# A four-layer graph kernel: the first block in four pieces, and the constants issued later

**Profiler page.** The page is one execution under the profiler, slowest core; times in us unless marked ns, Lnnn a source line. Parts: engine busy times, 40 slices in busy tenths (PEclk is TensorE's granted clock), DMA queues, the critical chain, the costliest instruction groups (busy, mean ns, idle before and its releaser), DMA issues.

```text
span 1779.8 us, 19127 instructions
## 1 busy us (share of the span) xinstructions
PE 1754.0 (99%) x7664; PEld 1385.8 (78%) x7664; DVE 1181.2 (66%) x1186; ACT 892.3 (50%) x1112; POOL 0.2 (0%) x4
## 2 busy tenths in 40 slices
PE   6999999999999999999999999999999999999998
PEld 2567788888877888788878888788878888888886
DVE  4998989875574445454465446354497558889986
ACT  0223445745454345554464446454464446667775
POOL 0000000000000000000000000000000000000000
PEclk9999999999999999999999999999999999999999
DMA  9766456545575556465565557365566558998994
GB/s 361 315 228 239 171 221 252 219 153 203 190 282 189 190 183 260 171 226 197 191 237 213 199 204 282 133 244 191 206 244 236 213 193 321 369 365 341 392 388 158
DMA packets 66952, 425.79 MB, mean 239 GB/s; under 512 B 7984, under 2 KB 13872, under 8 KB 15920
## 3 DMA queue, kind: packets, MB, share of 16 engines
q1 hardware_dynamic: 59616, 421.55, 63.1%
q10 hardware_dynamic: 7248, 3.02, 0.6%
HBM read 422.45 MB, written 2.10 MB: 239 GB/s over the span
## 4 chain that ended last, share of the span: by engine, by line
PE 96%; DVE 2%; ACTq 1%; issue 0%; ACT 0%; DVEq 0%
PE ps_main L945 18%; PE ps_main L943 18%; PE ps_main L944 18%; PE ps_part L943 9%; PE ps_part L945 9%; PE ps_part L944 9%; PE ps_main L949 6%; PE ps_rows L954 4%; PE ps_h L991 2%; PE ps_h L996 2%; ACTq L710 1%; DVE acc L752 1%; PE ps_h L943 0%; PE ps_h L968 0%; PE ps_h L945 0%; PE ps_h L944 0%
## 5 line engine op out<-in xcount | busy, mean ns | idle before, releaser
L933 DVE TENSOR_TENSOR pool<-land,pool 128x2048 fp32r<-128x2048 f32 x362 | 823.8, 2288 | 409.7 <-ACT pool L642 368.1
L642 ACT CAST pool<-land 128x2048 fp32r<-128x2048 f32 x298 | 568.5, 1911 | 418.9 <-PE ps_part L945 268.2
L943 PE MATMUL ps_main<-pool,x_hi 128*128 128x512 f32 x1416 | 572.9, 405 | 0.0
L945 PE MATMUL ps_main<-pool,x_lo 128*128 128x512 f32 x1416 | 551.8, 390 | 0.0
L944 PE MATMUL ps_main<-pool,x_hi 128*128 128x512 f32 x1416 | 551.4, 389 | 0.0
L944 PEld LDWEIGHTS ps_main<-pool,x_hi 128*128 128x128 f32 x1416 | 266.0, 188 | 62.9 <-issue 10.6
L943 PEld LDWEIGHTS ps_main<-pool,x_hi 128*128 128x128 f32 x1416 | 266.0, 188 | 62.9 <-issue 10.3
L945 PEld LDWEIGHTS ps_main<-pool,x_lo 128*128 128x128 f32 x1416 | 265.8, 188 | 55.9
L943 PE MATMUL ps_part<-pool,x_hi 128*128 128x512 f32 x712 | 294.1, 413 | 0.7 <-DVE x_lo L884 0.7
L945 PE MATMUL ps_part<-pool,x_lo 128*128 128x512 f32 x712 | 277.7, 390 | 0.0
L944 PE MATMUL ps_part<-pool,x_hi 128*128 128x512 f32 x712 | 277.4, 390 | 0.0
(11 more groups left out here) (97 smaller groups left out, 740.9 us busy)
## 6 DMA issues: line engine op xcount, KB each, us to landing
land<-in_at SPq DMA_DIRECT2D x334, 1024.0 KB, 4.9
land<-in_a SPq DMA_DIRECT2D x64, 1024.0 KB, 6.6
x_res<-in_x SPq DMA_DIRECT2D x8, 256.0 KB, 13.7
out<-h ACTq DMA_DIRECT2D x8, 256.0 KB, 6.5
agg<-in_xt SPq DMA_DIRECT2D x4, 256.0 KB, 10.5
h<-in_xt SPq DMA_DIRECT2D x4, 256.0 KB, 6.9
w_uv_W<-in_uv_W ACTq DMA_DIRECT2D x3, 64.0 KB, 13.9
w_vu_W<-in_vu_W ACTq DMA_DIRECT2D x3, 64.0 KB, 16.8
```

The costliest lines, as they stand in the source:

```text
L642: nc.scalar.copy(pool[:, HI[v], :], loaded(v)).then_inc(act_groups, 1)
L933: nc.vector.tensor_tensor(pool[:, RAW[v], :], loaded(v), pool[:, HI[v], :].bitcast(F32), ALU.subtract).then_inc(lo_done, 1)
L943: nc.tensor.matmul(bank[:, :], tile(hi, jt), block_hi, start=t.first and j == 0, stop=False)
L945: return nc.tensor.matmul(bank[:, :], tile(lo, jt), block_hi, start=False, stop=t.final and j == GJ - 1)
```

**Timings so far.**

- median of 3 runs: 1782.43 us (1781.34 to 1782.44)
- profiled execution: 1781.62 us, span 1779.8 us
- TensorE busy: 1754.0 us (99%)
- VectorE busy: 1181.2 us (66%)
- ScalarE busy: 892.3 us (50%)
- DMA, first of 40 slices: 361 GB/s (mean of the span: 239 GB/s)

**Task.**

```python
# layer 0: A' = a*adj + (1-a)*I;  deg = A'.sum(axis=1)
x = layernorm(x + relu((A' / deg) @ x @ W.T + b))
# layer 1: deg = clip(adj.sum(axis=1), 1)
x = layernorm(x + x @ W_self + (adj @ x / deg) @ W_neigh)
# layer 2: three rounds, each with a three-layer MLP (leaky relu)
for _ in range(3):
    v = mlp(adj @ u, uv_W1, uv_b1, ...)
    u = mlp(adj @ v, vu_W1, vu_b1, ...)
x = layernorm(x + v)
# layer 3
x = layernorm(x + (adj / rowsum) @ x @ W_in + (adj.T / colsum) @ x @ W_out)
```

**Modification.** The first block is loaded by four DMAs, each with a semaphore of its own, and TensorE waits for each piece ahead of its matmuls. ScalarE issues only alpha, `W_t` and the bias `b` at the start. It issues the other constants after the fifth block has landed, and TensorE waits for them at the first `turn` of the second product, and for `W_t` and `b` at the first `rows`. In the plan, ScalarE takes up `x0` and `mix_in` from step 120 on (before: `x0` at any time, `mix_in` after step 40), and an addition is counted with 11 steps instead of 10, so the order of all three engines is planned anew. The loads of the transposed x stand at other places of SyncE's queue.

```diff
-    LOAD, LATENCY, SYNC, HI, LO, ACC = 13, 9, 1, 9, 10, 10
+    LOAD, LATENCY, SYNC, HI, LO, ACC, ASIDE = 13, 9, 1, 9, 10, 11, 120
...
+        if self.t < self.ASIDE:
+            return
         n = self.x0_count
         if n < NCH - 1 and self.ended >= n:
             self.put("ACT", 4, ("x0", n), ("x0_hi", n))
...
-        if n < NCH and self.ended >= n and (not n or self.ready((0, n - 1, "mix"))) and self.t > 40:
+        if n < NCH and self.ended >= n and (not n or self.ready((0, n - 1, "mix"))):
...
         def wait_landed(eng, v):
-            eng.wait_ge(raw_in[RAW[v]], 16 * LOADED[v])
+            if v:
+                eng.wait_ge(raw_in[RAW[v]], 16 * LOADED[v])
+            else:
+                for j in range(GJ):
+                    eng.wait_ge(first_in[j], 16)
...
-                sp.dma_start(land[:, RAW[v], :], blocks[vis.row, vis.g]).then_inc(raw_in[RAW[v]], 16)
-                if vis.p == 0 and v % NG == 2:
-                    row = vis.row
+                if v:
+                    sp.dma_start(land[:, RAW[v], :], blocks[vis.row, vis.g]).then_inc(raw_in[RAW[v]], 16)
+                else:
+                    for j in range(GJ):
+                        piece = slice(j * CH, (j + 1) * CH)
+                        sp.dma_start(land[:, RAW[v], piece], blocks[vis.row, vis.g][:, piece]).then_inc(first_in[j], 16)
+                if v == 3 or vis.p == 0 and v % NG == 6 and vis.row < NCH - 1:
+                    row = 0 if v == 3 else vis.row + 1
...
-            small = [(w[k], mats[k]) for k in mats] + [(ident, ident_d)]
+            def over_rows(name):
+                return rows[name].rearrange("(a f) -> a f", a=1).to_broadcast([P, P])
+
+            act.dma_start(alpha_t[:, :], alpha.rearrange("(a f) -> a f", a=1).to_broadcast([P, 1])).then_inc(alpha_in, 16)
+            act.dma_start(w["W_t"][:, :], mats["W_t"]).then_inc(diff_in, 16)
+            act.dma_start(row_bias["b"][:, :], over_rows("b")).then_inc(diff_in, 16)
+            wait_landed(act, GJ)
+            small = [(w[k], mats[k]) for k in mats if k != "W_t"] + [(ident, ident_d)]
             small += [(col_bias[k], cols[k].rearrange("(p a) -> p a", a=1)) for k in cols]
-            small += [(row_bias[k], rows[k].rearrange("(a f) -> a f", a=1).to_broadcast([P, P])) for k in rows]
-            act.dma_start(alpha_t[:, :], alpha.rearrange("(a f) -> a f", a=1).to_broadcast([P, 1])).then_inc(alpha_in, 16)
+            small += [(row_bias[k], over_rows(k)) for k in rows if k != "b"]
             for dst, src in small:
                 act.dma_start(dst[:, :], src).then_inc(consts_in, 16)
...
                 if step == "deg":
-                    if row == 0:
-                        pe.wait_ge(consts_in, n_const)
                     pe.wait_ge(folded, row + 1)
...
                 if step == "turn":
+                    if e == NCH:
+                        pe.wait_ge(consts_in, n_const)
...
                     if kind == DIFF:
+                        if row == 0:
+                            pe.wait_ge(diff_in, 32)
                         pe.wait_ge(agg_done, e + 1)
...
                     if not vis.split:
-                        wait_landed(pe, t.v)
+                        if t.v:
+                            wait_landed(pe, t.v)
...
                 for j in range(2 * half, 2 * half + 2):
+                    if t.v == 0:
+                        pe.wait_ge(first_in[j], 16)
                     last = product(bank, t, j)
```

More of the change, by code:

```diff
@@ L436 @@
 RAW, HI = PLAN.raw_buf, PLAN.hi_buf
-LOADED = {v: sum(RAW[i] == RAW[v] for i in range(v + 1)) for v in RAW}
+LOADED = {v: sum(RAW[i] == RAW[v] for i in range(1, v + 1)) for v in RAW}
 SPLITS = {v: i for i, v in enumerate(PLAN.splits)}
@@ L519, in adj_resnorm @@
         xt_landed = [sem(f"xt_landed{i}") for i in range(2)]
+        first_in = [sem(f"first_in{j}") for j in range(GJ)]
         alpha_in = sem("alpha_in")
+        diff_in = sem("diff_in")
         consts_in = sem("consts_in")
@@ L560, in adj_resnorm @@
         stored = [sem(f"stored{i}") for i in range(2)]
-        n_const = 16 * (len(mats) + len(cols) + len(rows) + 1)
+        n_const = 16 * (len(mats) + len(cols) + len(rows) - 1)
         def source(p):
```

**Estimate beforehand.** TensorE, busy 1754.0 of 1779.8 us, was taken to bound the kernel. Savings of 2.5 + 6.3 + 3.1 = 11.9 us, against a 3 us charge, led to a likeliest 1773.5 us, between 1769.0 and 1779.5.

**After the run.** New time over old: 1.0032, so close to no change.

The changed kernel took 1787.99 us (median of 8 runs, 1787.44 to 1788.74) against 1782.20 us for the kernel before (8 runs, 1781.34 to 1783.93). The ratio is 1.0032, with a 95% interval of 1.0022 to 1.0042. The forecast was 1773.5 us, faster.

The account below looks back on a forecast made before the run.

Parts of the forecast that it names:

- the fold would come near the end of the first row's products: First row, VectorE: additions follow the block landings, so the fold ends near the products' end, freeing up to 6.3 us.
- The expected saving of 6.3 us: TensorE's stop before the first row-sum matmuls, waiting for VectorE's fold: up to 6.3 us was to be freed.
- The 3.1 us: Row-sum matmuls and next block, slow after TensorE's stop (1.84 against 0.79, 5.48 against 3.43 us): 3.1 us together to save.
- The charge for the late constants: After the first row: mix and row matmuls wait for ScalarE's scaling of the first xt chunk near 38 us; costs 3 us.
- this way to the other side: Constants hold ScalarE past 46 us, TensorE stops 10 us or more and goes slow: about 1784 us; slower had chance 0.06.
- 2.5 us for TensorE's earlier start: Kernel start: TensorE begins with 0.25 MB instead of 1 MB, 2.2 us, taken as 2.5 since constants also leave the way.
- the new order could win or lose little in the later stages: Stages after the start: TensorE shows no gaps there, so the new order changes little; no size was given.

**Why the prediction was wrong.**

**The main cause is what stands behind the late constants in ScalarE's order.** The issue of eighteen small DMAs occupied ScalarE from 22.7 to 45.3 us. The first high part of x and the scaling of the first xt chunk stand behind it, so they ran at 46.6 and 47.1 us. The low part on VectorE needs the high part, the fold of the row's sum stands behind the low part, and the row-sum matmuls need the fold; TensorE stopped for 12.6 us. With the wait ahead of the constants taken out and all else as changed, the stop was 1.1 us and the kernel took 1776.75 instead of 1787.99 us. With the constants as late as in the change, but the first three ScalarE operations ahead of them, it was 0.6 us and 1774.29 us. The late issue in that place costs 11.2 us; the rest of the change saves 5.8 us (1782.54 to 1776.75 us).

**The step that failed is that the fold would come near the end of the first row's products.** The prediction reasoned that with ScalarE's side work planned late the additions would follow the landings, and the fold with them. The first half was right: the additions began at 12.65 us and the eighth block's ended near 35.8 us. But the fold came at 47.9 us, since the new order only moved the low part from the head of VectorE's queue to the place ahead of the fold. The expected saving of 6.3 us became a loss of 6.3 us (a stop of 12.6 instead of 6.3 us). The 3.1 us that the prediction hoped to save of TensorE's slow stretch behind the stop were not saved either: the granted clock was 0.50 (1.2 GHz) from 42 to 54 us, the row-sum matmuls took 1.87 us and the block behind them 4.97 us, much as before (1.84 and 5.48 us).

**The charge for the late constants was mis-sized, at both ends.** The prediction put their start near 18 us and their length at 17 to 20 us, so that ScalarE would scale the chunk near 38 us, and charged 3 us for a wait at the mix. They started at 22.7 us, when the fifth block had landed, and took 22.6 us; the chunk was scaled at 47.1 us. Even with the fold moved ahead of the low part, so that it no longer hung on ScalarE, TensorE waited 10.0 us for the mix, and the kernel took 1786.03 us. The prediction did name this way to the other side: constants that hold ScalarE past 46 us, a stop of 10 us or more, and 1784 us. The queue was held until 45.3 us and the stop was 12.6 us, so the mechanism was seen; but slower was given a chance of only 0.06, and the price was 4 us too low.

**The first block's pieces were read too narrowly.** The prediction credited them with 2.5 us for TensorE's earlier start. TensorE started 1.4 us earlier (7.2 instead of 8.6 us), and in the changed kernel the longer stop swallowed it: 1.4 us won and 6.3 us lost leave 4.9 us, and the first row ended 4.7 us later. Yet the pieces alone, put into the kernel before, brought 7.3 us (1775.23 us). The issue of the constants then ended 4.5 us earlier, and the row-sum matmuls, which hang on it through ScalarE and VectorE, came 4.5 us earlier too; most of the rest is TensorE's slow stretch, which went with the stop. Why the constants were issued faster there is not shown.

**Not the whole loss lies in the first 60 us.** The prediction held that the new order could win or lose little in the later stages. Of the 7.0 us that the profiled span grew by, 4.7 us are there at the first row matmuls. Most of what remains stands at the change from the first product to the second, where TensorE waited 1.4 us and then, at a granted clock of 0.50, ran split matmuls at 0.40 to 0.47 instead of 0.23 us. Why the clock fell behind this wait was not found out: behind waits of 1.3 us (the fold moved first) and 1.5 us (the constants issued early) at the same place it stayed at 1.00.

**What to carry to other kernels.**

A queue that issues DMAs and also computes works in order: a DMA moved back in time moves all that stands behind it. So look for the first computation behind the moved issue and follow who waits for it, through every in-order engine, before counting what is saved. Where an operation is planned ahead, the plan has to know that the issues hold the engine. This one counts no time for them: it planned ScalarE's side work from step 120 on (an estimated 25 us, as an addition of 11 steps takes 2.29 us), while the queue was held until 45.3 us. Here it paid to move the constants behind the first computations, not only behind the first loads (1774.29 against 1787.99 us).

**What the runs showed of the hardware that was not expected.**

Issuing a small DMA can hold the issuing engine for long. In the changed kernel the first eleven of the late constants, 64 KB apiece, took 0.34 to 0.46 us each. The six columns of 0.5 KB behind them held ScalarE for 3.53 and 11.46 us (three each), the longest one for 6.66 us, and the last row for 2.31 us. The DMA share was 1.02 to 1.03 all the while (20 to 50 us), so full DMA engines alone do not tell the cheap issues from the dear ones; nor does the form alone, for a row of the same kind took 0.45 us when it was issued at 1.66 us. The three columns of the 11.46 us took 4.71 us when issued from 10.7 us on, in the kernel before with the pieces alone. What sets the time of an issue was not tried.

The Trainium skill, "DMA: Bandwidth & Descriptors", section "Issuing engines are not separate DMA queues", says that the time to initiate a DMA is usually small relative to the DMA itself. In this trace that holds for the matrices (0.45 us, against 6.5 to 24.6 us from issue to landing), less so for the three columns of the 11.46 us (2.31 to 6.66 us, against a median of 20.1 us to landing). Summed, it is 22.6 us for eighteen DMAs, on the engine that the critical path needed.

With the constants late, the blocks land about 2 us earlier: the addition of the eighth block began at 33.48 us with the constants behind ScalarE's first three operations, and at 35.52 us with the constants issued at the start. The late one of these two kernels, which differ in that and in where ScalarE's first operations stand, was 2.5 us faster (1774.29 against 1776.75 us).
